# One 4-KB product buffer moved from TensorE's ring to GpSimd's

**Profile.** One profiled execution on the slowest core, in us unless ns is written; L12 is line 12 of the kernel. 1 busy time (PEld: TensorE's weight loads), 2 busy tenths in 40 slices (PEclk: granted clock), 3 DMA queues, 4 the chain that ended last, 5 costly groups with the idle time before them and its releaser, 6 DMA issues. The chain is left out here.

```text
span 691.6 us, 14427 instructions; the slowest of 8 cores (679.5 to 691.6 us)
## 1 busy us (share of the span) xinstructions
PE 592.4 (86%) x5824; PEld 214.7 (31%) x5824; DVE 477.3 (69%) x785; ACT 334.9 (48%) x570; POOL 441.9 (64%) x307
## 2 busy tenths in 40 slices
PE   0599999995999987989999997999888887978863
PEld 0233333332222223323423422343222332333311
DVE  2789999743011112866778774989798989899993
ACT  0133223232677756666576674667633444444431
POOL 0677788844000000688889876996978778878892
PEclk9999999997999998999999998999999999999987
DMA  8989998863433460198867667765679877978874
GB/s 253 332 191 251 259 265 205 188 139 62 122 97 87 119 155 2 19 190 159 162 151 145 144 153 154 133 120 96 100 145 150 155 128 148 157 124 153 152 134 78
DMA packets 115201, 103.28 MB, mean 149 GB/s; under 512 B 71360, under 2 KB 104640, under 8 KB 113088
## 3 DMA queue, kind: packets, MB, share of 16 engines
q1 hardware_dynamic: 106064, 69.34, 38.9%
q0 software_dynamic: 9072, 33.03, 31.5%
HBM read 52.55 MB, written 66.58 MB: 172 GB/s over the span
## 5 line engine op out<-in xcount | busy, mean ns | idle before, releaser
L1362 POOL TENSOR_TENSOR sum_p<-sum_p,prod_p 128x1024 f32<-128x1024 f32 x115 | 294.3, 2559 | 30.1 <-DVE prod_p L1394 23.0
L1394 DVE TENSOR_TENSOR prod_p<-ps,val 128x1024 f32<-128x1024 f32 x115 | 135.7, 1216 | 42.8 <-POOL sum_p L1362 36.3
L1394 DVE TENSOR_TENSOR prod_d<-ps,val 128x1024 f32<-128x1024 f32 x102 | 118.3, 1214 | 17.3 <-ACT ps L1219 15.5
L989 PE MATMUL ps<-prod_d,base 64*64 64x512 f32 x816 | 103.7, 626 | 23.7 <-DVE prod_d L1394 13.2
L354 PE MATMUL ps<-x_in,bands 64*64 64x512 f32 x1024 | 118.8, 600 | 0.1
L931 PE MATMUL ps<-xh,wh 128*32 128x512 f32 x768 | 88.8, 595 | 4.4 <-ACT t L1135 1.2
L316 ACT ACTIVATE x_out<-ps,norm_b 128x512 f32<-128x512 f32 x64 | 40.5, 684 | 81.9 <-PE ps L354 81.8
L1381 DVE BATCH_NORM_STATS2 six_t<-t 128x6 f32<-128x512 f32 x32 | 19.7, 680 | 85.5 <-ACT t L1135 85.5
L958 PE MATMUL ps<-xm,base 128*32 128x256 f32 (+1 forms) x1024 | 72.1, 419 | 4.1 <-ACT acc L1207 1.1
L972 PE MATMUL ps<-t,w 128*32 128x256 f32 x1152 | 69.8, 390 | 1.5 <-ACT t L1224 1.5
L921 PE MATMUL ps<-xr,base 128*32 128x512 f32 x512 | 62.9, 626 | 6.8 <-DMA xr<-x 5.9
(11 more groups left out here) (77 smaller groups left out, 641.0 us busy)
## 6 DMA issues: line engine op xcount, KB each, us to landing
x_in<-x SPq DMA_DIRECT2D x16, 1072.0 KB, 9.1
x<-x_out SPq DMA_DIRECT2D x32, 512.0 KB, 6.9
xr<-x SPq DMA_DIRECT2D x64, 256.0 KB, 5.1
out<-x SPq DMA_DIRECT2D x128, 128.0 KB, 5.1
out<-acc POOLq DMA_DIRECT2D x32, 512.0 KB, 6.4
out<-sum_p POOLq DMA_DIRECT2D x31, 512.0 KB, 6.0
w_src<-wsrc SPq DMA_DIRECT2D x1, 384.0 KB, 24.7
w<-w2t SPq DMA_DIRECT2D x1, 288.0 KB, 24.4
```

The lines of the kernel that those rows point to most:

```text
L989: mm = nc.tensor.matmul(ps[H2 * side:H2 * side + H2, sums[a], :], same[rows, rows], d_slot(g, tap)[rows, a * HALF:(a + 1) * HALF], start=( ...
L1362: nc.gpsimd.tensor_tensor(total, total, prod_p[:, k % P_RING, :], ALU.add).then_inc(p_added, 1)
L1394: return nc.vector.tensor_tensor(dst.rearrange("p (m r w) -> p m r w", m=count, w=W), taps_of(tap).rearrange("p (m r w) -> p m r w", m=1, ...
```

**Timings so far.**

- time, median of 3 runs: 694.52 us (693.97 to 695.46)
- the profiled execution's own time: 693.43 us
- its span, slowest core (core 0); all cores: 691.6 us; 679.5 to 691.6 us
- busy: TensorE (PE), VectorE (DVE), ScalarE (ACT), GpSimd (POOL): 592.4 (86%), 477.3 (69%), 334.9 (48%), 441.9 us (64%)
- granted TensorE clock, mean of core 0: 0.961

**Reference program.**

```
# x: (16, 512, 64, 64) fp32
x = x + conv4x4(groupnorm32(x))                       # one 4x4 kernel for all channels
y = groupnorm32(x)
t = relu(group_norm(d4_1x1(y, w1), gamma, beta))      # 1x1 convolution
wv = einsum(w2, t) + b2                               # 9 weights for each pixel and group of channels
xv = d4_1x1(y, w_v)                                   # 1x1 convolution
out[c, p] = sum over the 9 taps of wv[tap, p] * xv[c, p + tap]
x = x + out
```

**Patch.** TensorE's ring gets 3 buffers in image 0 instead of 4, and with the four slots in `xh` 7 in image 1 instead of 8. GpSimd's ring gets 4 instead of 3. The memory taken, the instructions and their order on each engine stay as they are; which slot a product takes, and which earlier reader it waits for, is different.

```diff
-P_RING = 3
-D_RING = 4
+P_RING = 4
+D_RING = 3
+LAST_RING = D_RING + 4
...
     def d_place(at):
 
-        return at % D_RING if at < D_FIRST else (at - D_FIRST) % (2 * D_RING)
+        return at % D_RING if at < D_FIRST else (at - D_FIRST) % LAST_RING
 
     def d_user(at):
 
         if at < D_FIRST:
             return at - D_RING
-        if at >= D_FIRST + 2 * D_RING:
-            return at - 2 * D_RING
+        if at >= D_FIRST + LAST_RING:
+            return at - LAST_RING
         return max(n for n in range(D_FIRST) if d_place(n) == at - D_FIRST) if at < D_FIRST + D_RING else None
```

**Estimate beforehand.** The prediction took GpSimd as the engine with the least to spare in image 0 and VectorE as nearly saturated in image 1. Its sum was 694.5 - 3 + 1, about 692.5 us, range 686 to 699.

**After the run.** New time over old: 1.0115, so slower.

| | before | after |
|---|---|---|
| time, median | 693.11 us (685.78 to 700.08; 694.52 in the first three runs) | 697.94 us (694.63 to 704.71) |
| ratio, 95% interval | | 1.0115 [1.0082, 1.0148]: slower, by under 2% |
| span of the profiled execution, slowest core; all cores | 691.6 us; 679.5 to 691.6 | 693.9 us; 680.3 to 693.9 |
| first copy of TensorE's sum to the last instruction, median core | 397.0 us | 403.0 us |

By the medians of all twenty executions of each kernel the change costs 0.7%, by their means 0.9%.

The account below looks back on a forecast made before the run.

Parts of the forecast that it names:

- GpSimd's fourth slot: Image 0: one more slot lets VectorE run one addition, about 2.5 us, further ahead; about 3 us won.
- VectorE's stall may cost 1 us in all: Image 0, granules with four TensorE taps: the fourth product waits until TensorE has read the first; 1 us lost.
- VectorE waited only 1.0 us for TensorE's ring: Image 0, profile before: VectorE's wait for TensorE's ring, given as only 1.0 us.
- a sum of rates: Image 0: TensorE needs about 1.0 us a product, VectorE 1.2 us, so the fourth is there when TensorE comes.
- a longer wait for the store of sum_p: Image 0: part of VectorE's 33.3 us ahead of prod_p comes back as this wait, 14.1 us before.
- GpSimd's starving and TensorE's waits: Image 0: 6.7 us and 6.6 us, overlapping, are what can be won; half of one counted, about 3 us.
- image 1's seven slots: Image 1: seven slots for five taps a granule should leave VectorE with almost no wait for TensorE's ring, 0.1 us before.
- The path to a slower end that the prediction named: Image 0: TensorE begins sums late, VectorE feeds GpSimd late; 0.5 us in each of 10 granules, 699.5 us; slower: 0.27.

**Why the prediction was wrong.**

The prediction expected 692.5 us, 3 us won by GpSimd's fourth slot and 1 us lost by TensorE's; the kernel took 697.94 us, and the ratio to before is 1.0115 [1.0082, 1.0148]. The range, 686 to 699 us, held it; the direction was wrong.

Two measures are used below: the time from ScalarE's first copy of a sum to the end in the median of the eight cores of one profiled execution, called the second stage here, and the mean of the cores' spans over many executions.

- **Main cause.** In ten of image 0's sixteen granules VectorE makes four products for TensorE, and TensorE's ring of four was just these. With three, the fourth product's slot is freed by TensorE's sum of the same granule, and no longer by an older one. VectorE works in program order, so it stands there, with GpSimd's products and image 1's statistics behind it, until TensorE comes. Its wait for TensorE's ring went from about 1 to 36 us in the median core. With this slot taken away and nothing given to GpSimd, the second stage took 407.5 us instead of 397.0 us. With the rings as changed, but in all ten granules the fourth product put behind three GpSimd products, so that VectorE does this work before it may have to wait, the time was back at 1.0005 [0.9955, 1.0055] of before, and the mean span at 684.2 ± 0.8 us (before 684.1 ± 0.5, changed 688.5 ± 0.3). The same order in the kernel before gave nothing (397.4 us in one execution).
- **The step that failed: "VectorE's stall may cost 1 us in all".** With the slot taken away alone this term measured 10.5 us in the second stage of one profiled execution, and about 7.8 us in the mean span over five. Two readings led to it. One was that VectorE waited only 1.0 us for TensorE's ring: that showed that four slots were enough, not that one was spare. In granule 12 VectorE was done with the four products 6.1 us before TensorE began to read them, so the fourth slot was in use in all that time (6.1 us also in the median core). The other was a sum of rates, 1.0 us for TensorE's product against 1.2 us for VectorE's: it answers whether TensorE has to wait for the fourth, and it hardly did (its first matmul for a fourth product began at most 0.63 us after the matmul before it, where 0.38 to 0.41 us is usual, on all cores of the changed kernel). It says nothing on how long VectorE stands until TensorE begins.
- **Right in mechanism and roughly in size: GpSimd's slot.** It was put at 3 us, and beside a TensorE ring of three it was worth 4.5 us in the second stage (407.5 to 403.0 us), about 3.1 us in the mean span. VectorE's 33.3 us ahead of GpSimd's products fell to 2.2 us on the slowest core, and part came back as a longer wait for the store of sum_p, 14.1 to 22.7 us, as the prediction said. The gain was expected from GpSimd's starving and TensorE's waits. Against the kernel before GpSimd starves more, 10.9 against 6.7 us (slowest cores, 300 to 510 us), but that comes from TensorE's lost slot: with this slot taken alone it was 11.1 us there. In the mean of the cores, from 13 to 223 us after the first copy, it was 5.6 us before, 12.7 us with the slot taken alone and 10.5 us with GpSimd's slot added, and TensorE's waits for products went from 6.9 to 4.5 us with the added slot.
- **Right: image 1's seven slots.** No product waited for TensorE there, and from the fourth granule of image 1 both kernels take the same to the end, 142.5 and 142.6 us.
- **The path to a slower end that the prediction named** was the one that came: VectorE held at each fourth product, 699.5 us, with a chance of 0.27. Its price, 0.5 us in each of ten granules or 5 us in all, is near the net outcome (4.5 us in the mean span), in part by luck: it counted no gain of GpSimd's slot, and the lost slot alone cost more. And the loss doesn't grow evenly: the copies of the first twelve granules' sums come as early as before (154.9 us after the first copy before, 153.4 us after the change). Where four granules with four TensorE products follow each other, 12 to 15, VectorE is held 7.7 us (mean) and the statistics of the next image come 8 us late (183.6 against 175.5 us after the first copy, median core). VectorE then enters image 1 late, 3.2 us in the mean of the cores. It computes there with hardly a pause (144 products of 1.21 us, 174 of the 186 us that it had from there to the end before), so what is lost isn't made up. The fourth product moved in these four granules alone brought the time to 1.0007 [0.9965, 1.0048] and the mean span to 686.1 ± 0.3 us, 2.4 of the 4.5 us; moved in the others alone it gave 1.0057 [0.9998, 1.0117] and 687.9 ± 1.0 us, which settles nothing for their share. How much of the loss is the late statistics and how much GpSimd's late feed wasn't tried: both moved together in each run. The trace of the changed kernel shows no direct hold by the statistics: from granule 14 to the second granule of image 1 VectorE waited 7.0 us (mean of the cores), on every core for stores of sum_p alone and never for the weights that ScalarE makes ready with these statistics (before 8.6 us, most of it for GpSimd). Whether the late statistics reach VectorE by way of TensorE's sums and the stores stays open.
- **Not separated: TensorE's clock.** Its granted clock moved with the loss. In the mean over the executions that the ratios compare it was 0.965 before, 0.962 after, 0.965 with the fourth product moved in all ten granules and also in the last four, 0.962 with it moved in the first twelve alone. In the profile after, five of the eight cores show 3.4 us at 0.5 of the clock (the level of 1.2 GHz) that begin 183.6 to 190.0 us after the first copy, near TensorE's waits of 1.90 us for the statistics and up to 2.55 us for the first product of granule 14; before, no core has such a stretch from 150 to 205 us. As only the rings or VectorE's order differ, the stall comes first; but up to about 2.5 us of the loss, by an estimate from these means (0.003 to 0.004 of 688 us), may have reached the time by way of the clock.

The Trainium skill, page "Perfetto Trace Analysis", section "Optimization Strategy", says that a gap which repeats for a stretch on the engine that should be saturated can mean too little SBUF or PSUM for the next tile, and names the buffer count. The traces agree as to the buffer count, on an engine that was not the busiest there: VectorE's repeated gap ahead of GpSimd's products (33.3 us) was of that kind, and went to 2.2 us with one buffer more; the buffer taken for it opened another such gap, 23.7 us, ahead of TensorE's products (slowest core of each trace).

**What to carry to other kernels.**

Before a buffer is taken from a ring, name for each slot the read that frees it, and ask whether that read lies in the same batch: a ring as long as a batch lets the producer finish and go on, one slot less ties it to the start of the consumer's batch (here 10.5 us in a profiled execution, about 7.8 us over five). A small wait in the profile shows that a ring is long enough, not that it has room; the room is the time between the last write of a batch and its first read, here 6.1 us in granule 12. Where a slot can't be had, work that needs none can be put ahead of the write that waits: moving one product of each such batch behind three others brought the mean span from 688.5 ± 0.3 back to 684.2 ± 0.8 us (684.1 ± 0.5 before the change).

**What the runs showed of the hardware.**

The same program on eight cores ends at quite different times within one execution (680.3 to 693.9 us in the profile after), and the slowest core of the kernel before moved between 685.78 and 700.08 us, 2.1%, which is more than the 1.15% looked for. The mean of the cores' spans moves less: over 20 executions of the changed kernel its standard error is 0.3 us, that of the slowest core 0.6 us. With the fourth product moved in the last four granules alone, the slowest core's ratio, 1.0007 [0.9965, 1.0048], can't be told from the kernel before; the mean span, 686.1 ± 0.3 us, lies apart both from before (683.8 ± 0.5) and from the changed kernel (688.5 ± 0.3).
